# A four-layer graph network on one core: ranks stored by SyncE, ring cleared beside the table's reload, masks reloaded between the attention layers

## The chip, the cores and the metric

One core of a Trainium2 chip runs the whole program. The metric is the device time of one execution in microseconds. The profile is a separate execution of the same program.

## What is computed

N = 4096 nodes with 256 features; `adj` is a 0/1 matrix of 4096 x 4096 with about five ones in a row, the diagonal included. Four layers follow one another, each with a residual and a layer norm:

```python
mask = (adj > 0); deg = mask.sum(1)
x = LN(x + relu(concat(x@W_self + b_self, (mask@x / max(deg, 1))@W_nb + b_nb) @ W_comb + b_comb))
# layer one: 8 heads of 32, masked scores, softmax, and 1/8 for the largest one of each row
attn = softmax(Q@K.T * SCALING + (Q@we.T + be) + where(adj > 0, 0, -inf))
x = LN(x + ((attn == attn.max(-1)) / 8) @ V)
# layer two: one head, plain masked attention
x = LN(x + softmax(where(adj == 0, -inf, Q@K.T / 16)) @ V @ Wo.T + bo)
# layer three: s = adj @ x[:, 0]
x = LN(x + relu(x @ w_self.T + s[:, None] * w_neigh.sum(1)))
```

## The kernel before

The nodes are worked in T = 32 tiles of P = 128 rows. Every engine runs its own program; semaphores (`wait_ge`, `then_inc`) order them, and the order of the work within an engine is written out by hand.

**Layer zero** (`a_gpsimd`, `a_sync`, `a_tensor`, `a_scalar`, `a_vector`). GpSimd loads the adjacency tile by tile with a cast from int32 in memory to fp8 in `adj8` (`load`, L293); 2 MB are read and 512 KB written for a tile. TensorE aggregates against `xp`, a table of the whole x in the first 8192 words of `region`. VectorE makes out of each row a list of its neighbours (`lists`) and ranks all nodes by degree (`classes`, `ranks`), so that the tiles after this have a common number of neighbours, `CAPS[t]`: 15 for tile 0, then 8, 8, 7, 7, 6 and so on down to 1; in all 143. When the ranks are known (semaphore `ranked`), GpSimd stores them beside the rows in memory (L310), scatters 32 pieces of the table of lists to memory by rank (`make_table`, L314) and loads it back in the order of ranks (L318). VectorE adds a bias to it (L1320). SyncE stores each tile's rows and its keys and values (`store`, L356 and L357), and waits at its end for all of these (`st_out`), as GpSimd does at the end of `clear`.

`clear` sets to zero what the gathers of layer one will write into. They use a ring made of the first 27 * 528 words of `region` and of the space of the last SPARED = 6 adjacency tiles. VectorE clears the first half of the table `xp` (L805), GpSimd the six tiles' space (L323) and the second half of `xp` (L324).

**Layer one** (`first_layer`). For each tile GpSimd gathers its own rows and, with one indirect DMA each, the rows of its `CAPS[t]` neighbours (`gather`, L1136). VectorE multiplies keys with queries, sums, takes the largest and multiplies the values; TensorE sums them (`total`), ScalarE normalises (`root`, `normalize`), TensorE turns the result (`turn`) and projects it into layer two's query space (`project`), and ScalarE copies these out (`turned`, `query2`). SyncE stores x2 and q2 in one loop: x2 of tile t, then q2 of tile t - 2. `normalize` works on two tiles behind one `root`. There are three buffers for x2 and three for q2.

**Layer two** (`second_layer`). GpSimd first waits for all x2 stores, since its gathers read x2. It then gathers `CAPS[t]` neighbours of each tile into a ring of RING2 = 40 slots. Tile 0 has slots 0 to 15, tile 1 16 to 24, tile 2 25 to 33; tile 3 begins at slot 0 again, and so waits for tile 0's sums (`summed`). From tile 5 on GpSimd also scatters a finished tile into `yst` (`scatter`, L1455), and at tiles 6 to 11 it reloads one of the six adjacency tiles (`load_mask`, L1459), which layer three needs. VectorE computes scores (L1548), ScalarE the exponentials and the weighting (L1517, L1522), TensorE the sums; VectorE divides (L1579). SyncE loads two weights and a bias, and the own x2 and q2 rows of each tile.

**Layer three** is a block of its own that begins when all engines have ended the former.

Of the kernel before, what the change touches and what calls it, by code (L numbers as in the profile page):

```python
# [132 lines left out]
def build_program(nc, dram, out):  # L133

    with ExitStack() as ctx:
# [150 lines left out]
        def a_gpsimd(pool):  # L286
# [22 lines left out]
            side = rows1.rearrange("(t p two) w -> p t two w", p=P, two=2)[:, :, 0:1, 2 * D:ROW]  # L309
            pool.dma_start(side.rearrange("p t a o -> p t (a o)"), listf[:, :, :]).then_inc(s["tab_in"], 16)  # L310

        def make_table(pool):
            for t in range(T):
                pool.indirect_dma_start(  # L314
                    out=table, out_offset=bass.IndirectOffsetOnAxis(ap=rank[:, t:t + 1], axis=0),
                    in_=tabw[:, t, :], in_offset=None).then_inc(s["table_out"], 16)
            pool.wait_ge(s["table_out"], 16 * T)
            pool.dma_start(tabw[:, 0:T, :], table.rearrange("(t p) n -> p t n", p=P)).then_inc(s["tab_in"], 16)  # L318
            pool.wait_ge(s["tab_in"], 32)

        def clear(pool):
            pool.wait_ge(s["agg_done"], T)
            pool.memset(adj8[:, T - SPARED:T, :, :].rearrange("p t c i -> p (t c i)").bitcast(F32), 0.0)  # L323
            pool.memset(carve(CLEAR, CLEAR), 0.0).then_inc(s["cleared"], 1)  # L324
            pool.wait_ge(s["cleared"], 2)
            for u in range(2):
                pool.wait_ge(st_out[u], 32 * (T // 2))

        def a_sync(sp):
# [28 lines left out]

            load_own(0)
# [7 lines left out]
            for a in range(T + 2):  # L367
                if 1 <= a < T - 1:
                    load_own(a + 1)
# [204 lines left out]
        def a_vector(dve):  # L574
# [230 lines left out]
            dve.memset(carve(0, CLEAR), 0.0).then_inc(s["cleared"], 1)  # L805
# [344 lines left out]
        def first_layer():  # L1150
# [64 lines left out]
            def tensor(pe):  # L1215
# [41 lines left out]
                for t in range(T + 4):  # L1257
# [3 lines left out]
                    if t >= 4:  # L1261
# [3 lines left out]
                    if t < T:  # L1265
                        total(t)
                    if 3 <= t < T + 3:
                        turn(t - 3)

            def scalar(act):  # L1270
# [34 lines left out]
                for t in range(T + 4):  # L1305
                    if t + 1 < T:
                        own_turned(t + 1)
                    if t % 2 and 3 <= t <= T + 1:
                        root(t - 3)
                        normalize(t - 3)  # L1310
                        normalize(t - 2)
# [5 lines left out]
            def vector(dve):  # L1317
                front, back = Steps(dve, S["front"], 0, paced), Steps(dve, S["back"], 0, paced)
                dve.wait_ge(s["tab_in"], 32)
# [92 lines left out]
        def second_layer():  # L1412
# [37 lines left out]
            def gpsimd(pool):  # L1450
# [9 lines left out]

                for k, name in enumerate(X_STORED):
                    pool.wait_ge(layer_sems[1][name], 16 * len(range(k, T, len(X_STORED))))
                late = 5
                for t in range(T):
# [10 lines left out]
                    if 6 <= t < 6 + SPARED:  # L1475
                        load_mask(pool, T - SPARED + t - 6)
# [160 lines left out]
        with nc.Block() as block:  # L1637
            @block.gpsimd
            def _(pool):
# [6 lines left out]
                with pool.Else():  # L1646
                    pool.sem_inc(u3["mask_in"], 16 * SPARED)
                    pool.wait_ge(s["tab_in"], 16)
# [351 lines left out]
```

## Time and profile before

| | |
|---|---|
| three runs | 1044.35, 1045.78, 1049.6 us |
| median | 1045.78 us |
| the profiled execution's own time | 1049.03 us |
| its span (first to last instruction) | 1047.2 us |
| busy share of TensorE, VectorE, ScalarE, GpSimd | 77%, 66%, 32%, 42% |
| mean granted clock of TensorE | 0.896 of full speed |

Times within the profile count from the start of the span. An engine's idle time stands in brackets ahead of an instruction with what ended it; "issue" means that it waited for nothing that the profile shows. A DMA issued by GpSimd counts as busy for the time of its issue; "to landing" runs from the start of the issue to the completion of the transfer. PE is TensorE, PEld its weight load, DVE VectorE, ACT ScalarE, POOL GpSimd, SPq the queue of SyncE.

### The profile page before, as it was taken

The page shows a single profiled execution, that of the slowest core. Times are in us where ns is not written, and L with a number is a line of the kernel's source. Part 1 is how long each engine was busy: PE and PEld are TensorE (multiplying, and loading weights), DVE is VectorE, ACT ScalarE, POOL GpSimd, SP SyncE. Part 2 cuts the span into 40 slices and gives each one's busy share as a digit, 9 for nine tenths or more (in the row PEclk, how much of TensorE's full clock was granted, in tenths as well). Part 3 has the DMA queues.
Part 4 walks back from the last instruction along what each step waited for, and adds up shares of the span by engine and source line. Part 5 has one row for each costly group of instructions (what it writes and reads, how often), then busy time and mean ns, then how long its engine had stood idle before and what let it go on. Part 6 is the DMA issues. An engine that isn't in the chain of part 4 may idle for free. (4 is left out here: it accounts for less than half of the span.)

```text
span 1047.2 us, 14762 instructions
## 1 busy us (share of the span) xinstructions
PE 801.8 (77%) x4416; PEld 530.0 (51%) x4416; DVE 692.3 (66%) x2178; ACT 338.7 (32%) x938; POOL 435.6 (42%) x436
## 2 busy tenths in 40 slices
PE   6979999999999997227787889845666677643884
PEld 5735555555555453116665667624444445432763
DVE  4687778888888833367888899804654556741475
ACT  0513333234332343000112223324443444421375
POOL 1400000000000066777777777257777777730000
PEclk9989999999999998559899999967888988986987
DMA  8666787867873132556888989543479644415012
GB/s 282 68 71 114 120 136 119 135 129 126 128 128 87 62 114 90 152 168 197 243 267 270 279 296 299 171 144 115 120 140 178 162 133 151 137 50 183 1 66 95
DMA packets 77950, 155.15 MB, mean 148 GB/s; under 512 B 13041, under 2 KB 41715, under 8 KB 77872
## 3 DMA queue, kind: packets, MB, share of 16 engines
q0 software_dynamic: 31200, 95.35, 43.8%
q1 hardware_dynamic: 46672, 58.87, 16.3%
q8 instruction: 35, 0.57, 0.2%
q14 instruction: 43, 0.35, 0.1%
HBM read 184.28 MB, written 34.77 MB: 209 GB/s over the span
## 5 line engine op out<-in xcount | busy, mean ns | idle before, releaser
L495 PE MATMUL ps<-s_region,s_adj 128*128 128x512 f16 x1024 | 244.2, 382 | 0.0
L1136 POOL DMA_INDIRECT s_region<-x,s_region x143 | 150.2, 1050 | 69.4 <-issue 42.4
L495 PEld LDWEIGHTS ps<-s_region,s_adj 128*128 128x128 fp8e4 x1024 | 98.4, 98 | 115.3 <-issue 20.4
L1490 PE MATMUL ps<-s_region,s_cf 128*128 128x256 f32 x350 | 104.0, 457 | 63.5 <-ACT s_region L1522 63.5
L1136 POOL DMA_INDIRECT s_region<-rows,s_region x133 | 133.6, 1004 | 43.4 <-issue 40.3
L1548 DVE CUSTOM_DVE_ANT_0 ps<-s_region 128x256 f32<-128x256 f32 x175 | 69.0, 457 | 104.3 <-DMA s_region<-x,s_region 103.9
L293 POOL DMA_DIRECT2D s_adj<-in_adj_tiles x32 | 17.4, 543 | 263.2 <-PE ps L422 233.5
L1490 PEld LDWEIGHTS ps<-s_region,s_cf 128*128 128x128 f32 x350 | 75.9, 228 | 90.3 <-ACT s_region L1522 62.7
L1522 ACT ACTIVATE s_region<-s_region 128x256 f32<-128x256 f32 x175 | 73.3, 496 | 1.0
L1226 PE MATMUL ps<-s_region,s_cf 128*128 128x256 f32 x266 | 68.6, 412 | 0.0
L1334 DVE TENSOR_TENSOR s_region<-s_region,ps 128x1280 f32<-128x1280 f32 (+8 forms) x24 | 39.1, 1631 | 39.0 <-DMA s_region<-rows,s_region 36.8
L1226 PEld LDWEIGHTS ps<-s_region,s_cf 128*128 128x128 f32 x266 | 55.9, 210 | 9.3
L536 ACT ACTIVATE s_stat<-s_stat 128x1 f32<-128x1 f32 x32 | 6.5, 203 | 151.6 <-DVE s_stat L739 151.6
L1759 PE MATMUL ps<-s_weights,s_region 128*128 128x256 f32 x128 | 40.7, 447 | 11.2 <-ACT s_region L1806 10.6
L1502 PE MATMUL ps<-s_weights,s_region 128*128 128x256 f32 x128 | 36.5, 408 | 15.1 <-ACT s_region L1526 15.1
L1136 POOL DMA_INDIRECT s_adj<-rows,s_region x42 | 42.2, 1004 | 12.8 <-issue 12.5
L526 ACT ACTIVATE s_region<-ps,s_rdeg 128x256 f32<-128x256 f32 x32 | 15.2, 474 | 76.8 <-issue 62.5
L1396 DVE TENSOR_TENSOR s_region<-s_region,ps 128x1280 f32<-128x1280 f32 (+8 forms) x24 | 39.2, 1632 | 0.8
L1455 POOL DMA_INDIRECT yst<-s_region x32 | 32.9, 1028 | 15.8 <-issue 7.9
L1377 DVE TENSOR_REDUCE s_region<-s_region 128x40 f32<-128x1280 f32 (+8 forms) x24 | 38.7, 1614 | 0.1
L1296 ACT ACTIVATE s_comb<-ps 128x256 f32<-128x256 f32 x32 | 12.3, 384 | 78.6 <-PE ps L1234 74.2
L1224 PE MATMUL ps<-s_region,s_cf 128*128 128x256 f32 x48 | 17.1, 439 | 26.8 <-DVE s_region L1396 26.7
(243 smaller groups left out, 1588.3 us busy)
## 6 DMA issues: line engine op xcount, KB each, us to landing
s_adj<-in_adj_tiles POOLq DMA_DIRECT2D x38, 512.0 KB, 8.7
rows<-s_region SPq DMA_DIRECT2D x32, 264.0 KB, 2.5
s_region<-in_xx SPq DMA_DIRECT2D x32, 256.0 KB, 5.5
rows<-s_region SPq DMA_DIRECT2D x32, 256.0 KB, 3.2
s_region<-yst SPq DMA_DIRECT2D x4, 1032.0 KB, 9.2
s_adj<-in_xT SPq DMA_DIRECT2D x4, 1024.0 KB, 9.2
x<-s_comb SPq DMA_DIRECT2D x32, 128.0 KB, 4.2
q<-s_weights SPq DMA_DIRECT2D x32, 128.0 KB, 4.5
```

Of the source, the lines that this page charges most:

```text
L495: mm = pe.matmul(BANK_A[a % 2], adj8[:, a, c, :], xp[:, c, :], start=(c == 0), stop=(c == T - 1))
L1136: pool.indirect_dma_start(out=out_ap, out_offset=None, in_=src, in_offset=bass.IndirectOffsetOnAxis(ap=idx, axis=0), bounds_check=last, oo ...
L1226: mm = pe.matmul(bank, ident, block[:, k, D:2 * D], start=False, stop=(k == CAPS[t]))
L1334: dve.tensor_tensor(keys, keys, q, ALU.mult).then_inc(S["multiplied"], 1)
L1377: front(dve.tensor_reduce(lg3, block[:, :, 0:D].rearrange("p s (h n) -> p s h n", n=HD), AX.X, ALU.add))
L1396: dve.tensor_tensor(values, values, pk3.rearrange("p s (h o) -> p s h o", o=1).to_broadcast([P, n, H, HD]), ALU.mult).then_inc(S["picked"], 1)
L1455: pool.indirect_dma_start(out=yst, out_offset=bass.IndirectOffsetOnAxis(ap=tabw[:, t, 2 * SLOTS:2 * SLOTS + 1], axis=0), in_=y2[t % YB], i ...
L1490: mm = pe.matmul(bank, ident, block[:, k, :], start=(k == 0), stop=(k == CAPS[t]))
L1502: mm = pe.matmul(ps[:, 2, 0:D], turnt[:, k * P:(k + 1) * P], both2[k], start=(k == 0), stop=(k == KD - 1))
L1522: act.activation(block[:, k, :], block[:, k, :], ACT.Copy, scale=p[:, k:k + 1]).then_inc(S["weighed"], 1)
L1548: ins = dve.tensor_tensor_reduce(spare, block[:, k, :], qb[t % LANES], 1.0, 0.0, ALU.mult, ALU.add, lg[t % 2][:, k:k + 1])
L1759: mm = pe.matmul(bank, x3T[v][:, k * P:(k + 1) * P], w3s[:, k, :], start=(k == 0), stop=(k == KD - 1))
```

## The change

- The store of the ranks (`side`) goes from the end of GpSimd's layer zero to SyncE, into its loop at `a == LISTED + 3 = 29`, with a semaphore of its own, `side_out`.
- `make_table` no longer waits for the reload. `clear` clears the six tiles' space right behind the reload's issue, and waits for the reload and for `side_out` after that. VectorE clears all 8192 words of `xp`; GpSimd's second clear is gone.
- The six mask reloads are issued in one go when all tiles of layer one are summed, before GpSimd waits for the x2 stores.
- At layer one's end ScalarE runs `root` and both `normalize` of tiles 30 and 31 at step t = 32, ahead of `query2(28)` and `turned(29)`; before, they ran at t = 33, after these. TensorE runs `project(27)` after `total(31)` and not before it.

```diff
--- before.py
+++ after.py
@@ -306,8 +306,6 @@
 
 
             pool.wait_ge(s["ranked"], 2)
-            side = rows1.rearrange("(t p two) w -> p t two w", p=P, two=2)[:, :, 0:1, 2 * D:ROW]
-            pool.dma_start(side.rearrange("p t a o -> p t (a o)"), listf[:, :, :]).then_inc(s["tab_in"], 16)
 
         def make_table(pool):
             for t in range(T):
@@ -316,12 +314,12 @@
                     in_=tabw[:, t, :], in_offset=None).then_inc(s["table_out"], 16)
             pool.wait_ge(s["table_out"], 16 * T)
             pool.dma_start(tabw[:, 0:T, :], table.rearrange("(t p) n -> p t n", p=P)).then_inc(s["tab_in"], 16)
-            pool.wait_ge(s["tab_in"], 32)
 
         def clear(pool):
             pool.wait_ge(s["agg_done"], T)
-            pool.memset(adj8[:, T - SPARED:T, :, :].rearrange("p t c i -> p (t c i)").bitcast(F32), 0.0)
-            pool.memset(carve(CLEAR, CLEAR), 0.0).then_inc(s["cleared"], 1)
+            pool.memset(adj8[:, T - SPARED:T, :, :].rearrange("p t c i -> p (t c i)").bitcast(F32), 0.0).then_inc(s["cleared"], 1)
+            pool.wait_ge(s["tab_in"], 16)
+            pool.wait_ge(s["side_out"], 16)
             pool.wait_ge(s["cleared"], 2)
             for u in range(2):
                 pool.wait_ge(st_out[u], 32 * (T // 2))
@@ -356,6 +354,11 @@
                 sp.dma_start(rows(r1, t), row1[t % 2][:, 0:ROW]).then_inc(st_out[t % 2], 16)
                 sp.dma_start(rows(kv1, t)[:, 0:2 * D], row1[t % 2][:, D:3 * D]).then_inc(st_out[t % 2], 16)
 
+            def side_ranks():
+                sp.wait_ge(s["ranked"], 2)
+                side = rows1.rearrange("(t p two) w -> p t two w", p=P, two=2)[:, :, 0:1, 2 * D:ROW]
+                sp.dma_start(side.rearrange("p t a o -> p t (a o)"), listf[:, :, :]).then_inc(s["side_out"], 16)
+
             load_own(0)
             load_own(1)
             sp.dma_start(web[:, 0:HD], dram["we"].to_broadcast([P, HD])).then_inc(s["w1_in"], 16)
@@ -365,6 +368,8 @@
                              dram[name].rearrange("(k p) n -> p k n", p=P)).then_inc(s["w1_in"], 16)
             sp.dma_start(wq1, dram["WQ1T"].rearrange("(k p) n -> p k n", p=P)).then_inc(s["w1_in"], 16)
             for a in range(T + 2):
+                if a == LISTED + 3:
+                    side_ranks()
                 if 1 <= a < T - 1:
                     load_own(a + 1)
                 if a >= 2:
@@ -802,7 +807,7 @@
                 if a == LISTED:
                     classes()
             post(T - 1)
-            dve.memset(carve(0, CLEAR), 0.0).then_inc(s["cleared"], 1)
+            dve.memset(carve(0, 2 * CLEAR), 0.0).then_inc(s["cleared"], 1)
 
 
         rowo = [carve(11520 + 512 * k, 512) for k in range(2)]
@@ -1258,12 +1263,14 @@
                     if t + 1 < T:
                         assert PLACE1[t + 1][1] is None or PLACE1[t + 1][1] < t
                         turn_own(t + 1)
-                    if t >= 4:
+                    if 4 <= t != T - 1:
                         project(t - 4)
                     if t + 1 < T:
                         ask(t + 1)
                     if t < T:
                         total(t)
+                    if t == T - 1:
+                        project(t - 4)
                     if 3 <= t < T + 3:
                         turn(t - 3)
 
@@ -1305,10 +1312,11 @@
                 for t in range(T + 4):
                     if t + 1 < T:
                         own_turned(t + 1)
-                    if t % 2 and 3 <= t <= T + 1:
-                        root(t - 3)
-                        normalize(t - 3)
-                        normalize(t - 2)
+                    if t % 2 and 3 <= t < T or t == T:
+                        last = t - 2 if t == T else t - 3
+                        root(last)
+                        normalize(last)
+                        normalize(last + 1)
                     if t >= 4:
                         query2(t - 4)
                     if 3 <= t < T + 3:
@@ -1316,7 +1324,8 @@
 
             def vector(dve):
                 front, back = Steps(dve, S["front"], 0, paced), Steps(dve, S["back"], 0, paced)
-                dve.wait_ge(s["tab_in"], 32)
+                dve.wait_ge(s["tab_in"], 16)
+                dve.wait_ge(s["side_out"], 16)
                 front(dve.tensor_scalar(negb[:, :, 0:SLOTS - 1], tabf[:, :, SLOTS + 1:2 * SLOTS], beb[:, 0:1], None, ALU.add))
                 front.wait()
                 for c in sorted(set(CAPS)):
@@ -1458,6 +1467,9 @@
                 def load_mask(pool, t):
                     pool.dma_start(adj8[:, t, :, :].rearrange("p c i -> p (c i)"), dram["adj_tiles"][t]).then_inc(u3["mask_in"], 16)
 
+                pool.wait_ge(layer_sems[1]["summed"], T)
+                for t in range(T - SPARED, T):
+                    load_mask(pool, t)
                 for k, name in enumerate(X_STORED):
                     pool.wait_ge(layer_sems[1][name], 16 * len(range(k, T, len(X_STORED))))
                 late = 5
@@ -1472,8 +1484,6 @@
                         gather(pool, block[:, 1 + k, :], x2, tabw[:, t, k:k + 1], N - 1, lane(S, "kv_in", t), True)
                     if t >= late:
                         scatter(t - late)
-                    if 6 <= t < 6 + SPARED:
-                        load_mask(pool, T - SPARED + t - 6)
                 for t in range(T - late, T):
                     scatter(t)
                 for k in range(YB):
@@ -1645,7 +1655,7 @@
                     sparse[1][4](pool)
                 with pool.Else():
                     pool.sem_inc(u3["mask_in"], 16 * SPARED)
-                    pool.wait_ge(s["tab_in"], 16)
+                    pool.wait_ge(s["side_out"], 16)
                     meet(pool, 1)
                     meet(pool, 2)
```

## Rows read from the trace of the kernel before

**Rows 1.** GpSimd's groups, 431 to 664 (busy us, mean ns | idle, releasers).
```profile
L1136 POOL DMA_INDIRECT s_region<-rows,s_region x133 | 133.6, 1004 | 43.4 <-issue 40.3 <-PE ps L1226 2.5 <-PE ps L1252 0.3
L1136 POOL DMA_INDIRECT s_adj<-rows,s_region x42 | 42.2, 1004 | 12.8 <-issue 12.5 <-PE ps L1252 0.3
```

**Rows 2.** The same groups from 688.5 to 935, layer two.
```profile
L1136 POOL DMA_INDIRECT s_region<-x,s_region x143 | 150.2, 1050 | 69.4 <-issue 42.4 <-DMA x<-s_comb 26.2 <-DVE s_region L1572 0.9
L1455 POOL DMA_INDIRECT yst<-s_region x32 | 32.9, 1028 | 15.8 <-issue 7.9 <-DVE s_region L1572 7.9
L1459 POOL DMA_DIRECT2D s_adj<-in_adj_tiles x6 | 3.7, 609 | 0.0
```

**Rows 3.** GpSimd's timeline (start, duration in us, instruction, idle before it).
```profile
369.60 1.72 POOL L310 DMA_DIRECT2D rows<-s_listf  x1 [58.12 <-DVEq L781]
...
411.31 0.97 POOL L314 DMA_INDIRECT table<-s_region,s_rank  x1 [0.30 <-issue]
414.53 1.76 POOL L318 DMA_DIRECT2D s_region<-table  x1 [2.25 <-issue]
421.54 5.22 POOL L323 MEMSET s_adj<- 128x6144 f32 x1 [5.25 <-DMA s_region<-table]
...
431.49 1.10 POOL L1136 DMA_INDIRECT s_region<-rows,s_region  x1 [1.02 <-issue]
```

**Rows 4.** VectorE's timeline ahead of layer one.
```profile
411.95 3.47 DVE L805 MEMSET s_region<- 128x4096 f32 x1 [0.80 <-issue]
421.52 5.50 DVE L1320 TENSOR_SCALAR s_listf<-s_region,s_beb 128x480 f32<-128x480 f32 x1 [6.09 <-DMA s_region<-table]
```

**Rows 5.** The last store of layer zero: its line, 420 to 421.
```profile
L357 SPq DMA_DIRECT2D rows<-s_region x1: 433/433/433, 420.2 to 420.2; - x1
...
DMA to landing us min/median/max: 2.7/2.7/2.7
```

**Rows 6.** TensorE's timeline: where tile 30's own input is used.
```profile
390.28 1.03 PE L445 MATMUL ps<-s_comb,s_region 128*128 128x256 f32 x4
```

**Rows 7.** SyncE's timeline in the last stage.
```profile
943.38 5.59 SPq L1711 DMA_DIRECT2D s_region<-yst  x4
```

**Rows 8.** Timeline of all engines at the end of layer one.
```profile
677.63 0.30 PEld L1224 LDWEIGHTS ps<-s_region,s_cf 128*128 128x128 f32 x2 [0.48 <-DVE s_region L1396]
...
679.23 0.43 DVE L1339 BATCH_NORM_STATS2 s_stat<-ps 128x6 f32<-128x256 f32 x1
...
683.44 0.16 DVE L1357 TENSOR_TENSOR s_region<-s_region 128x2 f32<-128x2 f32 x1 [3.04 <-ACT s_region L1282]
...
685.85 0.45 SPq L1193 DMA_DIRECT2D x<-s_comb  x1
...
688.55 1.00 POOL L1136 DMA_INDIRECT s_region<-x,s_region  x1 [26.16 <-DMA x<-s_comb]
```

**Rows 9.** Line of the mask loads, three issued from 20.7 to 21.8.
```profile
DMA to landing us min/median/max: 14.8/19.0/23.3
```

**Rows 10.** The page's DMA issues (count, KB each, median us to landing).
```profile
s_adj<-in_adj_tiles POOLq DMA_DIRECT2D x38, 512.0 KB, 8.7
...
x<-s_comb SPq DMA_DIRECT2D x32, 128.0 KB, 4.2
```

**Rows 11.** Line of the gathers issued just behind a mask load.
```profile
L1136 POOL DMA_INDIRECT s_region<-x,s_region x6: 997/1002/1291, 767.9 to 774.9; - x6
...
DMA to landing us min/median/max: 3.2/5.2/7.4
```

**Rows 12.** Landing of one load of own input (L351), issued at 140.3.
```profile
DMA to landing us min/median/max: 5.4/5.4/5.4
```

**Rows 13.** Timeline of VectorE and GpSimd at tile 0 of layer two.
```profile
709.09 0.43 DVE L1548 CUSTOM_DVE_ANT_0 ps<-s_region 128x256 f32<-128x256 f32 x1 [24.70 <-DMA s_region<-x,s_region]
...
726.20 0.16 DVE L1579 RECIPROCAL s_stat<-s_stat 128x1 f32<-128x1 f32 x1 [1.41 <-PE ps L1490]
...
729.62 1.00 POOL L1136 DMA_INDIRECT s_region<-x,s_region  x1 [0.30 <-issue]
```

## The prediction

> **What bounds the kernel now.** I read the page's busy table first (no engine over 77%), then each engine's groups of instructions in the two attention layers. In layer one GpSimd issues 133 + 42 = 175 indirect gathers of 1004 ns, with about 0.3 us of issue before each, and waits for other engines 3 us in all [rows 1]. 175 × 1.31 = 229 us, and the layer's first gather starts at 431.49. In layer two it is the same: 143 gathers and 32 scatters, and the only large wait inside is the 26.2 us in front of the first gather [rows 2]. So GpSimd sets the pace from 431.49 on: what comes ahead of its first gather, what it issues, and what makes it wait between its gathers go into the end one for one. TensorE, VectorE and ScalarE follow it. The last stage starts after layer two and the diff doesn't touch its work.
>
> Three places matter. Ahead of layer one, GpSimd's own timeline is a serial chain: a 1.72 us issue of the ranks' store, 32 scatters up to 411.31, the reload's issue at 414.53, a wait until 421.54 for its landing, one clear of 5.22 us, a second one, and the first gather [rows 3]. Between the layers GpSimd waits until 688.55 for the last x2 store, issued at 685.85 [rows 8]. And at tile 3 of layer two the gathers wrap in the ring of 40 slots onto tile 0's: they need tile 0 summed. Tile 0's data came at 709.09, VectorE saw it summed at 726.20, and GpSimd reached tile 3 at 729.62 without a wait: 3.4 us of slack [rows 13].
>
> **Part 1, ahead of layer one.** *Ranks stored by SyncE*: the 1.72 us issue and its 0.3 leave GpSimd; scatters, reload and landing come 2.0 sooner: the reload is issued at 412.5, and lands 7.0 later (414.53 to 421.54), at 419.5. SyncE issues the store behind that of tile 26. Its price there isn't in the trace: 4096 pieces of 64 bytes. The nearest row is four loads of 1024 pieces each, 5.59 us of SyncE [rows 7]; at the least it is 0.4, the issue of a large store [rows 5]. Behind it waits tile 30's input load, used at 390.28 [rows 6], which even after 5.6 us lands in time, so the term is 0; if that cover were gone the price is at most 5.6.
> *Clears*: VectorE's clear takes 3.47 for 4096 elements, so 6.9 for 8192: 411.95 + 6.9 = 418.9. GpSimd's 5.22 clear now runs from 414.3 (reload issue over) to 419.5, in the reload's shadow; the second clear (from 426.8 to 430.5, 3.7) is gone.
> *What is late next*: GpSimd also waits for layer zero's last stores. The very last was issued at 420.2 and landed 2.7 later, at 422.9 [rows 5]. Nothing in that chain is changed. With the 1.02 us that lie between the last clear and the first gather today [rows 3], the first gather starts at 423.9: **−7.6**. The table (419.5) and both clears are 3.4 us earlier than that landing.
> The bound: VectorE's L1320, 480 elements, took 5.50 us beside GpSimd's clear and ended with it [rows 4]. So the two engines can shut each other out. If VectorE's clear does that to GpSimd's, GpSimd's runs 418.9 to 424.1 and the first gather comes at 425.1: −6.4. VectorE's clear overlapped GpSimd's reload issue, which took 1.76 where the ranks' store without it took 1.72 [rows 3, 4], so I take −7.6.
> The Trainium skill (SBUF — State Buffer, Who interferes with whom) says that the pair of ports which the two share is an exclusive lock taken by whoever starts first, and that a VectorE instruction with at most one SBUF input outside its two-port modes stays clear of it. If the clear is outside these modes the sum stays at −7.6, if it is in one it becomes −6.4; the blocked L1320 agrees with the lock, and no row here shows two clears side by side.
>
> **Part 2, end of layer one.** Times from here are on before's clock; the 7.6 shifts all of them. Today VectorE stands 3.04 us, until 683.44, waiting for ScalarE's root of tiles 30 and 31, which stands behind tile 28's query copy and tile 29's turn [rows 8]. The new order puts root and both normalisations ahead of these two. But TensorE now does tile 27's projection after tile 31's sums; these didn't start later for it before, as they waited for VectorE until 677.63 [rows 8], so nothing is won there, and tile 27's query and tile 28's turn, which ScalarE still does first, come about 1 us later. Tile 31's store also queues on SyncE behind tile 28's query store. Of the 3.0 us I estimate that 1.0 is left on the store of tile 31: bounds 0 and 3.0. Part 3 covers it, so its term is 0.
>
> **Part 3, mask reloads.** GpSimd no longer issues six loads of 609 ns within layer two [rows 2], a busy issue with no cover: 6 × 0.61 = **−3.7**. They are issued where GpSimd waits anyway, from tile 31's sums at 679.2 [rows 8] to about 683. But each brings its tile in as 2 MB of int32 (the 512 KB of the row are what is written). One by itself lands in 8.7 us [rows 10]; three issued together landed 14.8, 19.0 and 23.3 us after issues 0.6 apart, so (23.3 − 14.8)/2 + 0.6 = 4.8 us apart [rows 9]. Six issued at 679.3 land last at 679.3 + 8.7 + 5 × 4.8 = 712.0 with nothing beside them.
> Layer two's gathers go into the same queue behind them. Does a gather pass a mask? Six gathers issued from 767.9 to 774.9 behind one mask load landed 7.4 us after issue, falling to 3.2 [rows 11]: they wait for it, and then come (774.9 + 3.2) − (767.9 + 7.4) = 2.8 us for five steps, 0.56 each, or 0.40 if the two 128 KB loads that SyncE has in the same stretch took as much each. I take 0.48: tile 0's 15 gathers land 7.2 after the last mask. Beside the masks SyncE moves 18 pieces of 128 KB (7 stores, 11 of weights, bias and rows); each costs the engines between 0 and 0.48; I take half, 4.3. Tile 0's data is complete at 712.0 + 4.3 + 7.2 = 723.5, against 709.09. The chain from data to sums took 726.20 − 709.09 = 17.1 [rows 13]: summed at 740.6. GpSimd wants tile 3's slots at 729.62: it stalls, **+11.0**. Bounds: +5.5 (gathers at 0.40, nothing for SyncE: tile 0 at 718.0) and +15.3 (all 18 at 0.48: 727.8).
> Behind the waiting gather stand all later gathers and scatters of GpSimd, and VectorE waits for them; tiles 1 and 2 are worked off meanwhile, and GpSimd isn't ahead by enough later to win it back, since it has no waits to shorten. The masks themselves are needed only in the last stage.
>
> **Sum.** −7.6 + 11.0 − 3.7 = −0.3. The profiled execution has a span of 1047.2 and a time of 1049.0, so 1046.9 and 1048.7. The median of the three runs is 1045.8, 3.2 below that execution, so 1045.5.
>
> **Rivals.**
> *Faster: the masks are hidden.* If the six take less of the engines than 4.8 each, or gathers slip between them, tile 0 is there by 712.5 and tile 3 doesn't wait: −7.6 − 3.7 − 1.0 = −12.3, 1033.5. For: one mask in its place today delays VectorE little, and the slack of 3.4 absorbs some. Against: the falling 7.4 to 3.2. Faster by over 0.5% (5.2 us) needs a stall under 6.1.
> *Slower: the last x2 stores queue behind masks.* A 256 KB load that SyncE issued while a mask load of GpSimd was under way took 5.4 us [rows 12], as if it had waited for all of it. Tile 31's store stands third on SyncE's queue (x30, q28, x31). If each waits for one mask, it lands behind the third at 679.3 + 8.7 + 2 × 4.8 + 1 = 698.6, the first gather comes at 699.5, 11 late, and tile 3 is reached at 740.6: the same +11.0 in another place, since tile 0's masks are then over. It decides from four masks on: if x31 lands after 704, the delay passes 16.5 and the sum +5.2; behind all six it lands at 713, some 25 late, and −7.6 − 3.7 + 25 = +13.7, 1059.5. Against: the median wait of such stores in layer one's heavy traffic is 4.2 us [rows 10].
> *The start doesn't come.* SyncE's many small pieces hold up the stores, or the clears collide badly: −7.6 shrinks to −2, and the sum is +5.0, 1050.8.
>
> **How the numbers follow.** Forecast 0.60, masks hidden 0.22, stores behind four masks or more 0.13, no start gain 0.05. Time 1045.5. The forecast's own range goes by its bounds: −7.6 + 5.5 − 3.7 = −5.8 and −6.4 + 15.3 − 3.7 = +5.2, 1040 to 1051. Reaching into the rivals until two in ten are out gives 1035.5 to 1052. A measurement here tells about 0.5% from nothing, so 1040.6 and 1051.0 are the limits of the classes. Faster: the hidden case and the edge of the forecast, 0.25. Slower: 0.15. Same: 0.60.
>
> **What would show it.** In the profile after: the first gather of layer one near 423.9, released by a store and not by a clear; six mask loads in a row about 7.6 before 679; tile 0's first score in layer two some 44 us after tile 31's sums, where it is 30 today (679.23 to 709.09); GpSimd idle at the 32nd gather of the layer; no mask load between later gathers. The prediction is wrong if GpSimd doesn't wait there, or if it waits twice: for the x2 store and again at tile 3.

## The result, and the profile after

| | before | after |
|---|---|---|
| median | 1045.59 us (1043.81 to 1049.6, 6 runs) | 1056.05 us (1053.69 to 1059.18, 6 runs) |
| after / before | | 1.0097, 95% interval 1.0069 to 1.0126 |
| profiled execution: span, its time | 1047.2, 1049.03 us | 1051.9, 1053.69 us |

The change makes the kernel slower by 10.5 us: outside the range of 1035.5 to 1052, and in the direction that had a chance of 0.15. The page of the changed kernel:

```profile
PE 792.1 (75%) x4415; PEld 523.1 (50%) x4416; DVE 688.4 (65%) x2178; ACT 338.1 (32%) x938; POOL 428.1 (41%) x434
...
s_adj<-in_adj_tiles POOLq DMA_DIRECT2D x38, 512.0 KB, 9.3
...
x<-s_comb SPq DMA_DIRECT2D x32, 128.0 KB, 4.6
```

The page tells little: medians of the landings rose from 8.7 to 9.3 us for the masks and from 4.2 to 4.6 for the x2 stores [rows 10], and TensorE is busy for less of a longer span. The two profiled executions differ by 4.7 us only (the changed kernel's is the fastest of its six), so they have to be compared by stretch. I cut both spans at the same five instructions: the activation that releases VectorE's last step of layer zero (ScalarE's L526 of tile 31, L531 after), the first and the last gather of layer one, the first and the last gather of layer two.

| stretch | before | after | difference |
|---|---|---|---|
| to tile 31's activation | 407.88 | 405.19 | −2.7 |
| to the first gather of layer one | 23.61 | 15.68 | −7.9 |
| layer one's gathers | 229.91 | 229.81 | −0.1 |
| to the first gather of layer two | 27.15 | 50.03 | +22.9 |
| layer two's gathers | 230.93 | 226.12 | −4.8 |
| to the end | 127.7 | 125.1 | −2.6 |

The first and last lines can't be put down to the change: over the 14 profiles of this study the activation comes anywhere from 402.02 to 408.65, and the stretch after the last gather takes 125 to 131. The four in between sum to +10.1, and the medians differ by +10.5. Before's mark is a row not shown so far, in ScalarE's timeline:

```profile
407.88 0.47 ACT L526 ACTIVATE s_region<-ps,s_rdeg 128x256 f32<-128x256 f32 x1 [0.26 <-issue]
```

**The start**, after: GpSimd's timeline, then VectorE's, SyncE's and ScalarE's of the same stretch, to set against [rows 3, 4, 5].

```profile
408.32 0.97 POOL L312 DMA_INDIRECT table<-s_region,s_rank  x1 [0.30 <-issue]
410.76 1.76 POOL L316 DMA_DIRECT2D s_region<-table  x1 [1.47 <-DMA table<-s_region,s_rank]
412.51 5.24 POOL L320 MEMSET s_adj<- 128x6144 f32 x1
420.87 1.09 POOL L1141 DMA_INDIRECT s_region<-rows,s_region  x1 [3.12 <-issue]
```

```profile
410.11 6.88 DVE L810 MEMSET s_region<- 128x8192 f32 x1 [1.66 <-issue]
417.62 0.47 DVE L1329 TENSOR_SCALAR s_listf<-s_region,s_beb 128x480 f32<-128x480 f32 x1 [0.62 <-DMA s_region<-table]
...
417.46 0.43 SPq L355 DMA_DIRECT2D rows<-s_region  x1
...
405.19 0.47 ACT L531 ACTIVATE s_region<-ps,s_rdeg 128x256 f32<-128x256 f32 x1 [0.25 <-issue]
```

The reload is issued 1.5 us after the last scatter's end instead of 2.3; GpSimd's clear stands right behind the issue instead of behind the landing, and the second clear is gone. GpSimd's 5.24 and VectorE's 6.88 lie beside each other (412.51 to 417.75, 410.11 to 416.99), and neither is longer than in the kernel before: 6.88 for 8192 elements is twice the 3.47 of [rows 4], and 5.24 is the 5.22 of [rows 3]. The first gather starts 1.1 after the landing of layer zero's last store (417.46 + 2.3 = 419.8), which is 2.0 later than the end of the clears, so that store sets it.

**Between the layers**, after: GpSimd's timeline, then SyncE's. L1468 is the mask load, L1198 the x2 store, L1201 the query store; in order of time SyncE issues here query 26, x 29, query 27, x 30, query 28, x 31, query 29.

```profile
650.68 1.00 POOL L1141 DMA_INDIRECT s_region<-rows,s_region  x1 [0.30 <-issue]
669.66 3.30 POOL L1468 DMA_DIRECT2D s_adj<-in_adj_tiles  x6 [17.98 <-PE ps L1231]
700.71 1.05 POOL L1141 DMA_INDIRECT s_region<-x,s_region  x1 [27.75 <-DMA x<-s_comb]
```

```profile
669.59 0.43 SPq L1201 DMA_DIRECT2D q<-s_weights  x1
670.06 0.45 SPq L1198 DMA_DIRECT2D x<-s_comb  x1
670.66 0.34 SPq L1201 DMA_DIRECT2D q<-s_weights  x1
673.45 0.32 SPq L1198 DMA_DIRECT2D x<-s_comb  x1
674.18 0.32 SPq L1201 DMA_DIRECT2D q<-s_weights  x1
674.54 0.54 SPq L1198 DMA_DIRECT2D x<-s_comb  x1
676.75 0.32 SPq L1201 DMA_DIRECT2D q<-s_weights  x1
```

GpSimd waits 27.75 us for the store of tile 31, behind the masks. Landings, from the views of the single lines: the six masks together; the store of tile 30; the query store of tile 28.

```profile
L1468 POOL DMA_DIRECT2D s_adj<-in_adj_tiles x6: 578/586/607, 669.7 to 672.4; - x6
...
DMA to landing us min/median/max: 8.6/20.4/32.4
...
L1198 SPq DMA_DIRECT2D x<-s_comb x1: 319/319/319, 673.4 to 673.4; - x1
...
DMA to landing us min/median/max: 15.8/15.8/15.8
...
L1201 SPq DMA_DIRECT2D q<-s_weights x1: 320/320/320, 674.2 to 674.2; - x1
...
DMA to landing us min/median/max: 20.5/20.5/20.5
```

First and last mask land at 669.66 + 8.6 = 678.3 and 672.4 + 32.4 = 704.8, 5.3 us apart from one to the next: 678.3, 683.6, 688.9, 694.2, 699.5, 704.8. Tile 30's store, issued at 673.45, lands 15.8 later at 689.3: just behind the third. Query 28 lands at 674.18 + 20.5 = 694.7, just behind the fourth. The first gather, for which tile 31's store has to be there, starts at 700.71, just behind the fifth. Query 27's landing isn't recorded, but ScalarE waits for it, as its buffer is used again: it came just before 684.17, behind the second mask.

```profile
684.17 0.39 ACT L1309 ACTIVATE s_weights<-ps 128x256 f32<-128x256 f32 x1 [6.22 <-DMA q<-s_weights]
```

How a store comes to wait for one whole mask can be seen in the DMA view from 672.5 to 676.5, before any mask has landed (q0 is GpSimd's side, q1 SyncE's; packets, MB, share of the 16 engines' time):

```profile
q0 software_dynamic: 94, 0.39, 93.3%
q1 hardware_dynamic: 89, 0.09, 8.2%
```

Both sides move at once, with as many packets of the one as of the other. A mask's packets are 0.39 MB / 94 = 4.1 KB and a store's 0.09 MB / 89 = 1.0 KB, that is one row each, so a mask and a store have 128 rows both. Over the next four masks, 678.3 to 699.4, the same view counts 576 packets against 575: 144 for each mask and for each transfer of SyncE, 128 rows and 16 small ones. By these shares a store's packet keeps an engine for 4.0 × 16 × 0.082 / 89 = 0.06 us and a mask's for 0.64: a store costs the engines next to nothing, but for every row of its own it waits for a row of a mask.

**Layer two**, after: GpSimd's gathers, and tile 0's first score and the 32nd gather, to set against [rows 2] and [rows 13].

```profile
L1141 POOL DMA_INDIRECT s_region<-x,s_region x143 | 149.0, 1042 | 71.1 <-issue 41.8 <-DMA x<-s_comb 27.7 <-DVE s_region L1582 0.9
```

```profile
721.22 0.43 DVE L1558 CUSTOM_DVE_ANT_0 ps<-s_region 128x256 f32<-128x256 f32 x1 [48.40 <-DMA s_region<-x,s_region]
...
742.07 1.00 POOL L1141 DMA_INDIRECT s_region<-x,s_region  x1 [0.31 <-issue]
```

The mask loads are gone from the layer, and nothing makes GpSimd wait at the 32nd gather: the stall on which the forecast rested isn't there.

### The profile page after: what moved, and what is told of

The parts are those of the page before. It is cut to its first block and busy times, and to the rows that moved or that the text cites. A ratio compares the mean times of both kernels' runs of the same rounds, so it can differ in the third digit from the quotient of the medians.

```text
span 1051.9 us, 14762 instructions
## 1 busy us (share of the span) xinstructions
PE 792.1 (75%) x4415; PEld 523.1 (50%) x4416; DVE 688.4 (65%) x2178; ACT 338.1 (32%) x938; POOL 428.1 (41%) x434
## 5 line engine op out<-in xcount | busy, mean ns | idle before, releaser
L1141 POOL DMA_INDIRECT s_region<-x,s_region x143 | 149.0, 1042 | 71.1 <-issue 41.8
L1500 PE MATMUL ps<-s_region,s_cf 128*128 128x256 f32 x350 | 105.3, 462 | 58.1 <-ACT s_region L1532 58.1
L1231 PE MATMUL ps<-s_region,s_cf 128*128 128x256 f32 x266 | 64.3, 392 | 0.0
L312 POOL DMA_INDIRECT table<-s_region,s_rank x32 | 31.4, 982 | 69.2 <-issue 69.2
L1512 PE MATMUL ps<-s_weights,s_region 128*128 128x256 f32 x128 | 36.7, 410 | 15.1 <-ACT s_region L1536 15.1
L1769 PE MATMUL ps<-s_weights,s_region 128*128 128x256 f32 x128 | 38.1, 424 | 11.6 <-ACT s_region L1816 10.6
L531 ACT ACTIVATE s_region<-ps,s_rdeg 128x256 f32<-128x256 f32 x32 | 15.2, 474 | 75.9 <-issue 61.8
L1229 PE MATMUL ps<-s_region,s_cf 128*128 128x256 f32 x48 | 17.1, 440 | 29.5 <-DVE s_region L1405 29.3
```

Source lines behind the costliest of these rows:

```text
L1141: pool.indirect_dma_start(out=out_ap, out_offset=None, in_=src, in_offset=bass.IndirectOffsetOnAxis(ap=idx, axis=0), bounds_check=last, oo ...
L1231: mm = pe.matmul(bank, ident, block[:, k, D:2 * D], start=False, stop=(k == CAPS[t]))
L1500: mm = pe.matmul(bank, ident, block[:, k, :], start=(k == 0), stop=(k == CAPS[t]))
L1512: mm = pe.matmul(ps[:, 2, 0:D], turnt[:, k * P:(k + 1) * P], both2[k], start=(k == 0), stop=(k == KD - 1))
L1769: mm = pe.matmul(bank, x3T[v][:, k * P:(k + 1) * P], w3s[:, k, :], start=(k == 0), stop=(k == KD - 1))
```

## The experiments

Medians in us; the ratio is that of each run to the kernel before on the same chip, estimated from all runs and not exactly the quotient of the medians. Behind it stand three of the stretches above, "start" (tile 31's activation to the first gather of layer one, 23.61 before), "between" (last gather of layer one to first of layer two, 27.15 before) and "layer two" (230.93 before).

| run | median | before | ratio (95%) | start | between | layer two |
|---|---|---|---|---|---|---|
| changed kernel | 1056.05 | 1045.59 | 1.0097 (1.0069–1.0126) | 15.7 | 50.0 | 226.1 |
| e1 masks back | 1034.80 | 1045.90 | 0.9906 (0.9883–0.9928) | 15.6 | 25.1 | 230.7 |
| e2 masks alone | 1064.01 | 1045.90 | 1.0178 (1.0157–1.0199) | 23.5 | 50.3 | 226.0 |
| e3 masks behind the wait | 1051.17 | 1045.90 | 1.0051 (1.0032–1.0069) | 15.5 | 28.4 | 241.8 |
| e4 two masks between | 1043.50 | 1045.90 | 0.9979 (0.9961–0.9997) | 15.7 | 33.6 | 229.0 |
| e5 start alone | 1037.60 | 1045.69 | 0.9918 (0.9895–0.9940) | 15.7 | 27.2 | 230.3 |
| e6 layer one's end alone | 1043.64 | 1045.69 | 0.9984 (0.9968–0.9999) | 23.5 | 25.1 | 229.8 |
| e7 e1, TensorE's order back | 1034.41 | 1045.69 | 0.9889 (0.9865–0.9913) | 15.7 | 24.4 | 230.0 |
| e8 three masks early | 1041.02 | 1045.69 | 0.9962 (0.9941–0.9983) | 15.5 | 32.9 | 227.9 |
| e9 four masks between | 1052.82 | 1044.74 | 1.0065 (1.0045–1.0084) | 15.7 | 43.5 | 228.0 |
| e10 x 31 ahead of query 28 | 1050.31 | 1044.74 | 1.0054 (1.0032–1.0075) | 15.7 | 43.7 | 226.7 |
| e11 ranks by SyncE alone | 1045.22 | 1044.74 | 0.9994 (0.9981–1.0007) | 22.4 | 26.7 | 229.4 |
| e12 e7 with e10's order | 1034.93 | 1044.74 | 0.9902 (0.9884–0.9920) | 15.7 | 23.6 | 230.0 |

**e1: the changed kernel with the masks back in layer two.**

```diff
-                pool.wait_ge(layer_sems[1]["summed"], T)
-                for t in range(T - SPARED, T):
-                    load_mask(pool, t)
...
+                    if 6 <= t < 6 + SPARED:
+                        load_mask(pool, T - SPARED + t - 6)
```

> The changed kernel with the six mask reloads back within layer two. Theory A (each store of SyncE waits for one whole mask load, so the last x2 store lands behind the fifth): the store of tile 31 lands 2 us after its issue, the layer's first gather follows layer one's first gather by 256 us and not by 279.8, and the time is 8 to 9 us below before: 1037. Theory B (the loss comes from layer two's gathers queued behind the masks): the same time, but B alone would not have moved the first gather. Theory C (the loss is in the new order at layer one's end): still some 10 us above before.

Measured 11.1 us under before. So parts 1 and 2 are worth 11, and the masks, in their new place, cost 21 (1056.05 against 1034.80): all of the loss and more.

**e2: the kernel before with the masks between the layers and nothing else**, e1's diff the other way round on the kernel before.

> The kernel before with the mask reloads issued between the layers and nothing else. Theory A: tile 31's store is again the fifth transfer of SyncE behind the first mask, lands at about 709, the first gather of layer two comes 22 us late, 3.7 us are saved on GpSimd: before + 18, 1064. Theory B: the first gather on time at 688.6 and a stall of 11 at tile 3: before + 7. Theory C: before + 0 to 7, the rest of the changed kernel's loss being its order.

+18.1 us, with the gap of 50.3 between the layers that the changed kernel has (50.0). Neither the new start nor the new order at layer one's end has a part in it. With the start's 7.9 off, e2 comes to 1056.1, the changed kernel's 1056.05.

**e3: the changed kernel with the masks issued behind the wait for the x2 stores**, so that no x2 store is in their way, but tile 0's gathers still are.

```diff
-                pool.wait_ge(layer_sems[1]["summed"], T)
-                for t in range(T - SPARED, T):
-                    load_mask(pool, t)
                 for k, name in enumerate(X_STORED):
                     pool.wait_ge(layer_sems[1][name], 16 * len(range(k, T, len(X_STORED))))
+                for t in range(T - SPARED, T):
+                    load_mask(pool, t)
```

> The changed kernel with the six masks issued behind the wait for the x2 stores and ahead of layer two's first gather. Theory A: the stores land undisturbed 2 us after issue, six masks cost 3.5 us of issue, and then the gathers queue behind 8.6 + 5 x 5.3 = 35 us of masks: tile 0 complete some 42 us after the wait ends, and GpSimd stalls at tile 3 until 17 us after that, 15 to 18 us in all; with -7.9 at the start, -1 at layer one's end and -3.7 for the issues: before + 4 to + 7. Theory B': gathers slip between masks and there is no stall: before - 9.

GpSimd's timeline of it, at the 31st and 32nd gather of layer two:

```profile
719.71 1.14 POOL L1141 DMA_INDIRECT s_region<-x,s_region  x1 [0.30 <-issue]
737.61 1.05 POOL L1141 DMA_INDIRECT s_region<-x,s_region  x1 [16.76 <-PE ps L1499]
```

Here the forecast's stall is: 16.8 us, at the gather that needs tile 0's slots. Layer two takes 10.9 more than before, or 15.5 more than the 226.3 that it takes without masks and without a stall (mean of the changed kernel, e2 and e10). The gathers do queue behind the masks. In the changed kernel the same wait is spent earlier: the first gather itself comes only after the fifth mask.

**e4 and e9: two and four masks between the layers, the rest back in layer two.** e9's edit (e4 has 2 in place of 4):

```diff
-                for t in range(T - SPARED, T):
+                for t in range(T - SPARED, T - SPARED + 4):
                     load_mask(pool, t)
...
+                    if 6 + 4 <= t < 6 + SPARED:
+                        load_mask(pool, T - SPARED + t - 6)
```

> The changed kernel with only two of the six masks between the layers, the other four within layer two. Theory A: one SyncE transfer waits per mask (x29, q27, then none left for x30, q28, x31), so tile 31's store lands just behind the second mask, 14 us after the first issue, and the first gather of layer two comes 7 to 9 us late; tile 0's gathers don't queue. Before - 7.9 + 8 - 1.2: before - 1, 1044 to 1046. If the stores are held only in proportion of the bytes queued ahead, it is a third of the six masks' 23 us as well, so the count tells less than which mask each store lands behind: x29 behind the first, q27 behind the second.

> The changed kernel with four mask reloads between the layers and two back in layer two. In the changed kernel tile 31's x2 store stood fifth among SyncE's transfers that had to let masks by (x29, q27, x30, q28, x31), and each let one by. Theory, one mask per SyncE transfer: here q28's store goes behind the fourth and last mask, and tile 31's right behind it without a fifth: first gather of layer two some 4.5 us sooner than with six (gap from the last gather of layer one some 45.5 instead of 50.0), two issues of 0.6 return to layer two: 3.3 us under the changed kernel, 1052.8. Rival, a store waits for all masks issued before it: the first gather comes behind the fourth as well, the same time; but with the rival, tile 30's store too lands behind the fourth and not the third. Rival, the delay grows in proportion to the bytes loaded (two masks cost some 3 us of it, six 23): a gap of 27 + 4 x 3.8 = 42, 1049.

e4 measured 1043.50, 2.4 under before (by the interval of the ratio 0.3 to 4.1) where the theory had 1, with the first gather 6.5 late instead of 7 to 9. e9 measured 1052.82 where the theory gave 1052.8, but a match to 0.02 is luck: the kernel before ran 0.9 faster in that series, so it is +8.1 against +7.2 expected, and the gap is 43.5 where 45.5 was expected and the rival by bytes had 42. By the time that rival is out (+3.4, against an interval of +4.7 to +8.8); the landings decide more plainly: the four masks, then tile 30's store, then query 28's.

```profile
L1468 POOL DMA_DIRECT2D s_adj<-in_adj_tiles x4: 588/596/610, 670.7 to 672.4; - x4
...
DMA to landing us min/median/max: 8.5/15.6/22.7
...
L1198 SPq DMA_DIRECT2D x<-s_comb x1: 320/320/320, 674.3 to 674.3; - x1
...
DMA to landing us min/median/max: 15.7/15.7/15.7
...
L1201 SPq DMA_DIRECT2D q<-s_weights x1: 319/319/319, 675.1 to 675.1; - x1
...
DMA to landing us min/median/max: 20.2/20.2/20.2
```

```profile
696.27 1.05 POOL L1141 DMA_INDIRECT s_region<-x,s_region  x1 [23.34 <-DMA x<-s_comb]
```

The masks land at 670.7 + 8.5 = 679.2 to 672.4 + 22.7 = 695.0. Tile 30's store is there at 674.33 + 15.7 = 690.0, one step (5.3) ahead of the last mask, and query 28 at 675.06 + 20.2 = 695.3, right behind it. That rules out the rival "a store waits for all masks that were issued before it": all four were issued by 672.9, before tile 30's store. Over zero, two, four and six masks the gap is 25.1 (e1), 33.6, 43.5 and 50.0: not even in steps, since the sixth stands behind the last store that matters.

**e10: the changed kernel, tile 31's x2 store issued ahead of tile 28's query store.** Nothing else differs, all six masks stay.

```diff
-                    if t >= 2:
-                        sp.wait_ge(S["q2_ready"], t - 1)
-                        sp.dma_start(q2[(t - 2) * P:(t - 1) * P, :], qo[(t - 2) % QB]).then_inc(S["q_out%d" % ((t - 2) % QB)], 16)
+                    for v in (t - 2,) if 2 <= t and t not in (T - 2, T - 1) else (T - 4, T - 3) if t == T - 1 else ():
+                        sp.wait_ge(S["q2_ready"], v + 1)
+                        sp.dma_start(q2[v * P:(v + 1) * P, :], qo[v % QB]).then_inc(S["q_out%d" % (v % QB)], 16)
```

> The changed kernel with six masks between the layers, but SyncE stores tile 31's x2 rows ahead of tile 28's query. Theory, each SyncE transfer lets exactly one mask by: tile 31's store is now the fourth instead of the fifth in that line, lands behind the fourth mask instead of the fifth, 5.3 us sooner, and the whole kernel is 5.3 us faster than the changed one: 1050.8. Rival, a store waits for all bytes that were queued before it was issued, whatever stands ahead of it on SyncE: no change, 1056. My forecast of before the result (third in the line) would have needed this order and two places more.

1050.31 where the theory gave 1050.8: +5.6 against its own kernel before, where the changed kernel has +10.5. From the first mask's issue to the first gather it is 25.9 us instead of 31.1. One place forward on SyncE's queue is worth one mask. Tile 31's store, issued at 674.99, from its line's view:

```profile
L1198 SPq DMA_DIRECT2D x<-s_comb x1: 357/357/357, 675.0 to 675.0; - x1
...
DMA to landing us min/median/max: 20.7/20.7/20.7
```

It lands at 695.7, behind the fourth mask (670.75 + 8.7 + 3 × 5.3 = 695.4), where the changed kernel's came behind the fifth.

**e5: the kernel before with part 1 alone; e11: with the ranks' store moved to SyncE alone.**

> The kernel before with the changes ahead of layer one alone (ranks stored by SyncE, clears beside the reload). The changed kernel's trace has layer one's first gather 7.9 us sooner against the last aggregation than before. If that is worth its full length: before - 8, 1038. If the later stages take part of it back: before - 4 or less.

> The kernel before with one edit: the ranks are stored by SyncE instead of GpSimd. Theory: of the 7.9 us that the start gains, 2.0 come from the 1.72 us issue and its 0.3 that leave GpSimd, as the scatters, the reload and both clears of the serial chain move up by as much: first gather 21.6 us after tile 31's activation instead of 23.6, 2.0 us faster than before, 1043.6. The other 5.9 belong to the clears. Rival: the many small pieces on SyncE hold up its loads or stores by the 2 us that its next issue took: no gain, 1045.6.

e5 gives 8.1 us, as its start stretch (7.9). e11 shows how little of that the ranks' store is: 1.2 us in the profile (22.4 against 23.6), and by the clock between 2.0 gained and 0.7 lost. GpSimd's timeline of e11: first and last scatter, reload, both clears, first gather, to set against [rows 3].

```profile
368.47 1.04 POOL L312 DMA_INDIRECT table<-s_region,s_rank  x1 [59.65 <-issue]
...
408.36 0.97 POOL L312 DMA_INDIRECT table<-s_region,s_rank  x1 [0.30 <-issue]
410.80 1.76 POOL L316 DMA_DIRECT2D s_region<-table  x1 [1.47 <-DMA table<-s_region,s_rank]
417.67 5.22 POOL L322 MEMSET s_adj<- 128x6144 f32 x1 [5.12 <-DMA s_region<-table]
422.83 3.77 POOL L323 MEMSET s_region<- 128x4096 f32 x1
427.60 1.09 POOL L1142 DMA_INDIRECT s_region<-rows,s_region  x1 [1.00 <-POOL s_region L323]
```

VectorE's copy of the ranks, which releases GpSimd, ends at 366.60 here and at 369.24 before. The first scatter comes 1.87 after it, where before the whole store (1.72) lay in a gap of 2.39: about 1.5 us between the release and the first scatter pass in any case, and the store had been running in them. I had counted 2.0 for the issue and its gap. 0.5 came there; another 0.8 between last scatter and reload (1.47 idle instead of 2.25). That leaves 6.7 of the 7.9 to the clears.

**e6: the kernel before with the orders of ScalarE and TensorE at layer one's end alone; e7: e1 with TensorE's old order; e12: e7 with e10's order on SyncE.** e7's edit on top of e1:

```diff
-                    if 4 <= t != T - 1:
+                    if t >= 4:
                         project(t - 4)
...
-                    if t == T - 1:
-                        project(t - 4)
```

> The kernel before with the new order at layer one's end alone. The kernel with masks back had tile 31's x2 store 2.0 us sooner against layer one's last gather than before; if that is this order's doing, before - 2, 1044, and not the 1.0 of the prediction. If it comes of the shift of the whole layer: before - 0.

> The changed kernel with masks back within layer two and TensorE's projection of tile 27 ahead of tile 31's sums again; ScalarE's new order stays. If TensorE's part costs about 1 us, as the prediction has it, tile 31's store comes another 1 us sooner than in the run with masks back: before - 11. If it is what makes ScalarE's order pay, the gain falls to before - 8.

> The changed kernel with the masks back in layer two, TensorE's old order at layer one's end, and tile 31's x2 store ahead of tile 28's query on SyncE. Without masks in the way a SyncE transfer costs its issue and the wait for the query only: theory, tile 31's store is issued 0.7 us sooner, some 1033.7, 11.9 us under the kernel before; rival: the query store lands beside it and nothing is won, 1034.4.

In the gap between the layers part 2 is worth 27.15 − 25.06 = 2.1 us, and e6's median has it (−2.05; by the interval of the ratio −0.1 to −3.3). TensorE's half of it works against ScalarE's: without it the gap is 24.4, 0.7 shorter, and with SyncE's order turned as well 23.6. The medians don't show these last two steps: e12 was expected 11.2 or 11.9 under before and is 9.8 under. e1, e7 and e12 can't be told apart; they are the fastest kernels of the study, 9.8 to 11.3 us under the kernel before.

**e8: three masks right behind layer one's last gather, three in layer two.** They wait for tile 25's sums only and are issued at 647.86, 1.0 us after the layer's last gather instead of 19.0, so that they would be over before tile 31's store.

```diff
-                pool.wait_ge(layer_sems[1]["summed"], T)
-                for t in range(T - SPARED, T):
+                pool.wait_ge(layer_sems[1]["summed"], 26)
+                for t in range(T - 3, T):
                     load_mask(pool, t)
...
+                    if 6 <= t < 9:
+                        load_mask(pool, T - SPARED + t - 6)
```

> The changed kernel with three masks (those whose ring space is free by then) issued right behind layer one's last gather, behind the sums of tile 25, and the other three within layer two. Theory A: they are over 19 us after their issue, ahead of the stores of tiles 30 and 31, which land 2 us after issue; stores of tiles 26 to 28 wait one mask each, which only the buffers feel. 1.8 us less than with all masks within layer two: before - 11.6. If the waiting stores hold up a buffer of x2 on ScalarE, the end of layer one comes later and it is before - 8 or worse.

The main forecast (11.6 under) missed: it is 4.7 under before, where e1 has 11.1. What came is the alternative, a store that holds up a buffer on ScalarE, though a query's and not an x2's. The waits in layer one's last 25 us of it (us in total, times, longest):

```profile
ACT s_weights L1309 <- DMA q<-s_weights: 10.8, 2, 7.4
PE ps L1239 <- ACT s_weights L1309: 7.7, 3, 3.7
...
DVE s_region L1343 <- PE ps L1257: 6.6, 1, 6.6
```

The masks were over by 669.3 as planned, and tile 31's store itself was quick. But two query stores, issued at 648.3 and 649.4, had queued behind them and landed at 660.5 and 669.5; ScalarE waited 3.4 and 7.4 us for their buffers to come free, and TensorE's projection and VectorE's step behind it: the whole end of the layer moved back. The gap is 32.9 instead of 25.1.

## Why the prediction was wrong, point by point

*What bounds the kernel*: held. Where GpSimd's gathers start and what makes them wait goes into the end: the four stretches sum to +10.1 where the medians differ by +10.5. Over the twelve experiments the same sum, from one profile each, is within 2.2 us of the medians' difference but for e11 and e12, which are 3.6 and 3.1 slower than it.

*Part 1, −7.6*: held, at −7.9, with the release by the last store as forecast (the first gather 15.7 after the activation). One term inside was too large: the ranks' store gave 1.2 (e11), not 2.0. It didn't matter, since the store of layer zero set the time; the table and the clears were there 2.0 us before it (forecast 3.4). Of the two forecasts for the clears, side by side or one after the other, the first held. The Trainium skill (SBUF — State Buffer, Who interferes with whom) says that a VectorE instruction with at most one SBUF input, outside the two-port modes, does not contend with GpSimd: the trace is as that has it, 6.88 and 5.24 side by side, but no run shows which mode the clear is in. That the engines can shut each other out held too: the bias on the table, 5.50 us beside GpSimd's clear in [rows 4], takes 0.47 at 417.62, where that clear is all but over. SyncE's price for the small pieces was 0.45 of issue, a landing of 6.5 us, and 2.10 instead of 0.34 for the next load's issue; all covered, as forecast.

*Part 2, 0 behind part 3, 1.0 left by itself*: it is 2.1 by itself (e6), within the bounds of 0 to 3.0, and 0.2 behind the masks (gap 50.3 in e2, 50.0 in the changed kernel).

*Part 3, issues −3.7*: measured −4.6 (230.9 less 226.3). Besides the 6 × 0.61 the gathers as a group take 1.2 us less (150.2 and 149.0 for the 143): some of those right behind a mask load took up to 1.29 instead of 1.00 [rows 11].

*Part 3, stall at tile 3, +11.0*: **this step failed.** The stall exists where the stores are out of the way (e3, 16.8), but in the changed kernel GpSimd doesn't wait at the 32nd gather, which the prediction itself named as a sign of being wrong; the masks cost 22.9 us of gap between the layers instead. What the forecast had as rival, the x2 stores that queue behind masks, is the mechanism; it had 0.13 for four masks or more, at +5.2 to +13.7, and was given that little for two reasons. First, the count: "tile 31's store stands third on SyncE's queue (x30, q28, x31)", and with three masks it comes to the same +11.0. The trace of before shows SyncE's issues around the masks' moment of 679.3:

```profile
679.42 0.43 SPq L1196 DMA_DIRECT2D q<-s_weights  x1
679.89 0.45 SPq L1193 DMA_DIRECT2D x<-s_comb  x1
680.39 0.45 SPq L1196 DMA_DIRECT2D q<-s_weights  x1
685.01 0.32 SPq L1193 DMA_DIRECT2D x<-s_comb  x1
685.37 0.43 SPq L1196 DMA_DIRECT2D q<-s_weights  x1
```

Query 26 is issued at 679.42, x 29 at 679.89 and query 27 at 680.39: behind the first mask too, if only by 0.6 us (in the changed kernel by 0.4, 669.66 to 670.06). By these rows tile 31's store is at least the fifth, and the rival's own formula then gives 679.3 + 8.7 + 4 × 4.8 + 1 = 708.2, a first gather at 709.1, 20.6 late, and −7.6 − 3.7 + 20.6 = +9.3: 1055. Second, its chance: the forecast charged SyncE's 18 pieces by their bytes, at most 0.48 us each, and put the waiting store at 0.13, though [rows 12] showed a transfer of SyncE that took 5.4 us, as much as lies between two masks. e9 and e10 settle that: each of SyncE's transfers comes through with one mask. As a price for the engines 0.48 was of the right size (by the shares above 8 rows × 0.06 = 0.47 us on each engine, an estimate), but it isn't what the store itself waits: 8 rows of a mask at 0.64, some 5.1 us.

The Trainium skill (DMA: Bandwidth & Descriptors, Queues, rings and completion order) has each DMA engine go round-robin between queue rows, a packet at a time, typically 9 to 17 descriptors and 64 at most. As an estimate from the page's figures, 128 rows over 16 engines are 8 descriptors, so one turn would be a mask's whole share of an engine. The trace agrees with the round-robin and not with that size of a turn: 89 rows of SyncE passed beside 94 of the first mask before that mask had landed, and from 673 to 674 it is 21 and 21, so the turn here is one row or a few. No run varies the number of rows of a load, so whether a transfer of fewer rows gets through sooner isn't shown.

*The scale of what was missed*: masks 5.3 us apart instead of 4.8 are 2 us by the fifth; the rest is the count. The price of six masks is thus +22.9 + 2.1 (what part 2 saves in the same gap) = 25.0, less 4.6, so 20 us; e1 against the changed kernel measures 21.

*One sum of the prediction is wrong*: for the rival without a gain at the start −2 + 11.0 − 3.7 is +5.3 and not +5.0. Nothing else uses it.

## What to carry to other kernels

A stretch in which an engine only waits is a free place to issue a load, but not a free place to transfer one: ask which small transfers will be issued during it and who waits for them. Count every one that comes after the load's issue, of all buffers, from the trace's own issue times, and charge each the time of a whole load if it has as many rows as the load (128 both here), not its share of bytes. Where large loads must overlap such stores, put the store that others wait for first on its queue, and see that no buffer's release waits for a store that stands behind a load (e8).

## What was not expected of the hardware

Three stores of 128 KB (x 30, query 28, query 29) took 15.8, 20.5 and 28.2 us to land while six casting loads of 2 MB each (int32 in, 512 KB out) were queued on GpSimd's side; with none in flight tile 30's lands in 1.7 us (e1, e6). By the view of packets they shared the engines with the masks row for row, so that 128 KB took as long to get through as 2 MB. Giving one store its place before another brought it and what waited for it 5.2 us forward (e10).

With nothing ahead of it on GpSimd, the first scatter came 1.87 us after the end of VectorE's copy of the ranks, which releases it (e11; the same in e5 and e9), while a plain DMA's issue started 0.36 after (369.24 to 369.60 before): moving an instruction of 1.72 us off the engine ahead of it brought it forward by 0.5.
